# Second attention of a fused cross-attention program: last key tile packed to two value products a head

### Which function is being tuned?

```python
def _L1_xattn_ref(latents, context, Wq, Wk, Wv, Wo):     # 32 heads of 128, in 4 groups that share keys and values
    hidden_states = jnp.concatenate([context, latents], axis=1)        # 1601 + 256 = 1857 rows
    q = (latents @ Wq).reshape(b, q_len, N_KV_HEADS, N_GROUPS, HEAD_DIM)
    k = (hidden_states @ Wk).reshape(b, kv_len, N_KV_HEADS, HEAD_DIM)
    v = (hidden_states @ Wv).reshape(b, kv_len, N_KV_HEADS, HEAD_DIM)
    scores = jnp.einsum('bqhgd,bkhd->bhgqk', q, k) * scale
    attn = jax.nn.softmax(scores.astype(jnp.float32), axis=-1).astype(q.dtype)
    out = jnp.einsum('bhgqk,bkhd->bqhgd', attn, v)
    return out.reshape(b, q_len, N_HEADS * HEAD_DIM) @ Wo

x = x + _L1_xattn_ref(_layernorm(x, axis=-1), ctx_4096, L1_xattn_Wq, L1_xattn_Wk, L1_xattn_Wv, L1_xattn_Wo)
```

### What does the change do?

The 63 unused rows of the last tile take part of the work. In the tile's hi slot these rows hold the lo values of keys 0 to 62, and in the lo slot rows 0 to 64 hold the hi values again, followed by the lo values of keys 2 to 64. The hi weights are followed by a copy of the weights of keys 0 to 62, and the last two columns of the lo weights hold the hi weights of keys 63 and 64. One matmul of each slot with all 128 rows then gives the same sum as the three before. ScalarE makes the two small copies right behind the hi weights; the transposes wait for them. In the first attention the last value tile is stored by four DMAs in place of one.

```diff
+DUP = 128 - REST
+V_STORES = (32, 80)
...
+            def last_values(b):
+
+
+                to = v_scr[b].rearrange("h p (t s n) -> p h t s n", t=KT0, s=2)[:, :, KT0 - 1]
+                v = vst[:, 1, :, 0]
+                for s in range(2):
+                    sp.dma_start(to[0:REST, :, s, :], v[0:REST, :, 1, :]).then_inc(v_stored[1], 16)
+                sp.dma_start(to[REST:128, :, 1, :], v[0:DUP, :, 0, :]).then_inc(v_stored[1], 16)
+                sp.dma_start(to[REST:128, :, 0, :], v[REST - DUP:REST, :, 0, :]).then_inc(v_stored[1], 16)
+
             def value_stores(b, k):
                 t0, t1 = VPARTS[k]
                 sp.wait_ge(v_staged, b * len(VPARTS) + k + 1)
+                if t1 == KT0:
+                    last_values(b)
+                    return
...
                 G = u * GRP + h
                 sp.wait_ge(pv_done, G + 1)
-                sp.wait_ge(h_done, G * QT + q + 1)
+                sp.wait_ge(hi_packed, G * QT + q + 1)
                 sp.dma_start_transpose(pT[:, h % 2, 0:KT1, q * 128:(q + 1) * 128], hl[:, q, 0, :]).then_inc(t_done[q], 16)
+                sp.wait_ge(lo_packed, G * QT + q + 1)
                 sp.wait_ge(lo_done, G * QT + q + 3)
...
                 nc.scalar.activation(hl[:, q, 0, 0:NK], sc[:, q, :], ACT.Copy, scale=rs[:, q, 3:4]).then_inc(h_done, 1)
+                nc.scalar.activation(hl[:, q, 0, NK:NKA], sc[:, q, NK - LAST:NK - LAST + DUP], ACT.Copy,
+                                     scale=rs[:, q, 3:4]).then_inc(hi_packed, 1)
+                nc.scalar.activation(hl[:, q, 1, NKA - LAST + DUP:NKA], sc[:, q, NK - LAST + DUP:NK], ACT.Copy,
+                                     scale=rs[:, q, 3:4]).then_inc(lo_packed, 1)
...
-                    r = 128 if kt < KT1 - 1 else LAST
-                    v = [vb[0:r, e, kt, HD:2 * HD], vb[0:r, e, kt, 0:HD]]
-                    last = mm3(nc, turned, v, [pT[0:r, h % 2, s * KT1 + kt, :] for s in range(2)], kt == 0, kt == KT1 - 1)
+                    if kt < KT1 - 1:
+                        v = [vb[:, e, kt, HD:2 * HD], vb[:, e, kt, 0:HD]]
+                        mm3(nc, turned, v, [pT[:, h % 2, s * KT1 + kt, :] for s in range(2)], kt == 0, False)
                 if kt == KT1 - 1:
-                    last.then_inc(pv_done, 1)
+                    nc.tensor.matmul(turned, vb[:, e, kt, HD:2 * HD], pT[:, h % 2, kt, :], start=False, stop=False)
+                    nc.tensor.matmul(turned, vb[:, e, kt, 0:HD], pT[:, h % 2, KT1 + kt, :], start=False,
+                                     stop=True).then_inc(pv_done, 1)
```

More of the change, by code:

```diff
@@ L580, in _ @@
                 sp.wait_ge(s, 16 * (2 * NB + 1))
-            for s in v_stored:
-                sp.wait_ge(s, 32 * (NB + 1))
+            for n, s in zip(V_STORES, v_stored):
+                sp.wait_ge(s, n * (NB + 1))
             for s in w_stored:
@@ L621, in _ @@
                 act.sem_inc(s, 16)
-            for s in v_stored:
-                act.sem_inc(s, 32)
+            for n, s in zip(V_STORES, v_stored):
+                act.sem_inc(s, n)
             act.wait_ge(padded, 1)
@@ L699, in batch @@
                     if kt % 4 == 0:
-                        act.wait_ge(v_stored[kt // 4 % 2], 32 * (b + 1) + kt // 8 * 16)
+                        act.wait_ge(v_stored[kt // 4 % 2], V_STORES[kt // 4 % 2] * (b + 1) + kt // 8 * 16)
                     act.wait_ge(p_ready, p_at(b, "v", kt))
@@ L1255, in attention1 @@
         oT = sb("oT", [128, 2, 2, NTOK], fp16)
-        s_ready, nb_ready, e_done, r_ready, h_done, lo_done = (
-            sem(n) for n in ("s_ready", "nb_ready", "e_done", "r_ready", "h_done", "lo_done"))
+        s_ready, nb_ready, e_done, r_ready, h_done, lo_done, hi_packed, lo_packed = (
+            sem(n) for n in ("s_ready", "nb_ready", "e_done", "r_ready", "h_done", "lo_done", "hi_packed", "lo_packed"))
         t_done = [sem(f"t_done{q}") for q in range(QT)]
```

### What does the profiler show before the change?

One profiled execution on the slowest core, in us unless ns is written; L12 is line 12 of the kernel. 1 busy time (PEld: TensorE's weight loads), 2 busy tenths in 40 slices (PEclk: granted clock), 3 DMA queues, 4 the chain that ended last, 5 costly groups with the idle time before them and its releaser, 6 DMA issues. The chain is left out here.

```text
span 2384.3 us, 40123 instructions
## 1 busy us (share of the span) xinstructions
PE 2232.4 (94%) x14958; PEld 1439.8 (60%) x14958; DVE 1740.2 (73%) x2663; ACT 1308.2 (55%) x1963; POOL 363.4 (15%) x339
## 2 busy tenths in 40 slices
PE   6998989887699999998999999899999989999978
PEld 4444444433367666766676766667676667776655
DVE  5454545448588878887887888788778878888866
ACT  3232323225376666665666666566667656666631
POOL 2898888400000000000000000000000000000000
PEclk8999999999899999999999999999999999999998
DMA  9677788533599998999999899999989999998970
GB/s 262 232 211 252 208 273 218 174 99 70 156 181 168 167 182 145 190 195 195 168 168 186 143 194 195 195 165 170 186 142 187 198 191 165 175 189 153 160 129 36
DMA packets 1161877, 421.67 MB, mean 177 GB/s; under 512 B 1111506, under 2 KB 1113554, under 8 KB 1161682
## 3 DMA queue, kind: packets, MB, share of 16 engines
q1 hardware_dynamic: 1148290, 381.21, 81.5%
q0 software_dynamic: 10240, 33.56, 4.2%
q10 hardware_dynamic: 3152, 4.20, 0.5%
HBM read 98.52 MB, written 45.63 MB: 60 GB/s over the span
## 5 line engine op out<-in xcount | busy, mean ns | idle before, releaser
L1345 ACT ACTIVATE weights<-ps,row_max 128x1024 f32<-128x1024 f32 (+1 forms) x512 | 525.3, 1031 | 403.2 <-DVE row_max L1416 403.0
L1414 DVE TENSOR_REDUCE row_max<-ps 128x1 f32<-128x1024 f32 (+1 forms) x512 | 552.3, 1120 | 224.1 <-PE ps L60 224.1
L1395 DVE SCALAR_TENSOR_TENSOR weights<-weights,row_sum 128x1857 f16<-128x1857 f32 x256 | 550.0, 2148 | 31.9 <-ACT weights L1351 31.9
L1351 ACT ACTIVATE weights<-weights,row_sum 128x1857 f16<-128x1857 f32 x256 | 472.8, 1847 | 156.7 <-DMA weightsT<-weights 114.9
L58 PE MATMUL ps<-weightsT,values 128*128 128x256 f16 (+1 forms) x1920 | 523.7, 273 | 1.9 <-issue 1.8
L60 PE MATMUL ps<-weightsT,values 128*128 128x256 f16 (+1 forms) x1920 | 523.2, 273 | 0.0
L59 PE MATMUL ps<-weightsT,values 128*128 128x256 f16 (+1 forms) x1920 | 523.1, 272 | 0.0
L58 PE MATMUL ps<-keys,qT 128*128 128x512 f16 (+1 forms) x1024 | 373.8, 365 | 40.4 <-ACT weights L1345 28.6
L60 PE MATMUL ps<-keys,qT 128*128 128x512 f16 (+1 forms) x1024 | 372.0, 363 | 2.4 <-issue 2.4
L59 PE MATMUL ps<-keys,qT 128*128 128x512 f16 (+1 forms) x1024 | 372.4, 364 | 0.0
L1640 POOL TENSOR_TENSOR yhnd<-vend,mhalf 128x8 f32<-128x8 f32 x1 | 1.6, 1637 | 1687.2 <-DVE vend L91 1687.2
(11 more groups left out here) (263 smaller groups left out, 3404.6 us busy)
## 6 DMA issues: line engine op xcount, KB each, us to landing
values<-v_scr SPq DMA_DIRECT2D x16, 832.0 KB, 5.9
k_scr<-k_stage SPq DMA_DIRECT2D x16, 801.0 KB, 6.7
keys<-k_scr SPq DMA_DIRECT2D x16, 801.0 KB, 5.8
ctx_raw<-in_ctx_dram SPq DMA_DIRECT2D x12, 1024.0 KB, 13.5
v_scr<-v_stage SPq DMA_DIRECT2D x12, 1024.0 KB, 5.2
wp_raw<-in_L_xattn_Wq_dram POOLq DMA_DIRECT2D x32, 256.0 KB, 4.2
fp_raw<-in_L_ffn_w_up_dram SPq DMA_DIRECT2D x16, 512.0 KB, 5.1
wq_scr<-wp_spl POOLq DMA_DIRECT2D x32, 256.0 KB, 4.9
```

The lines of the kernel that those rows point to most:

```text
L1345: nc.scalar.activation(sc[:, q, o:o + w], scores_half(f), ACT.Exp, bias=mx[:, q, 2:3], scale=1.0 / (SQ * SX), accum_out=rs[:, q, f:f + 1]) ...
L1351: nc.scalar.activation(hl[:, q, 0, 0:NK], sc[:, q, :], ACT.Copy, scale=rs[:, q, 3:4]).then_inc(h_done, 1)
L1395: nc.vector.scalar_tensor_tensor(dst, src, scale, hi, ALU.mult, ALU.subtract).then_inc(done, 1)
L1414: last = nc.vector.reduce_max(mx[:, q, f:f + 1], scores_half(f), AX.X)
```

### What were the times without the change?

| what | value |
|---|---|
| median of 3 runs | 2383.72 us (2382.33 to 2386.28) |
| the profiled execution: its own time | 2386.08 us |
| the profiled execution: its span | 2384.3 us |
| TensorE (PE) busy | 2232.4 us, 94% |
| VectorE (DVE) busy | 1740.2 us, 73% |
| ScalarE (ACT) busy | 1308.2 us, 55% |
| 700 to 1000 us, in the second attention | PE 296.08, DVE 245.76, ACT 199.60 us of 300; clock 0.99 |
| store of four value tiles, `v_scr<-v_stage` | 1024.0 KB, 5.2 us to landing |

### What happened to the run time?

Change in run time: -0.32%.

The changed kernel took 2379.81 us (median of 19 runs), the kernel before 2389.05 us beside it (19 runs). The ratio is 0.9968, with a 95% interval of 0.9952 to 0.9983: 7.6 us less (0.0032 x 2389.05), between 4.1 and 11.5. The profiled execution of the changed kernel took 2374.52 us, its span 2372.7 us, which is 11.6 us under the profiled one of the kernel before: the traces tell where time went, and the many runs how much.

A forecast was written before the change was run, and what follows sets the result against it. TensorE was taken to set the pace in the second attention; 14 us saved, less 2 us for lengthened stalls and 1 us for stores, made 11 us less: 2372.5 us, range 2366 to 2383 us.

The forecast's parts named there:

- One matmul less a head: Second attention: removing one of 45 value matmuls from each of 128 heads saves 128 x 0.11 = 14 us.
- The small copies: Second attention: two activations, 0.4 us a half head, fit ScalarE's idle time except around loads; 2 us given back.
- the later start of the transpose: Around next unit and key group loads, a hi transpose 0.2 us later lengthens the stall; within the 2 us.
- The stores: Extra stores at the end of the first attention cost 1 us.
- The strongest way to the other side: Transposes' ring near TensorE's pace: 0.4 us in a third of 256 half heads costs 34 us, about 2404; slower: 0.09.

### Why the size was wrong: two small costs in places without slack

The change made the kernel 7.6 us faster (ratio 0.9968), and 11 were forecast. The direction was right and the time lay inside the range, but none of the three terms of the sum was measured at the size that was put in: that the gain came within a third of the forecast is luck, as a saving that was too small met costs that were too small. The outcome is made of a removed matmul that brings some 20 us, copies on ScalarE that take 8 to 11 back, and three more stores a batch that take 7.4 back. The medians of the parts, each measured alone, add up to about 5 us (22.5 less 10 less 7.4), inside the measured interval of 4.1 to 11.5.

**One matmul less a head: forecast at 14 us, measured at about 20.** The forecast took the step from one matmul to the next, 0.11 us and not the 0.27 us of its record, times 128 heads: 14 us. The step did vanish from the timeline. With the two matmuls alone, no copies and the old store, the kernel took 2365.41 us, ratio 0.9906 (0.9871 to 0.9941), so 22.5 us less and hardly under 14. The second attention was 19.6 us shorter in its trace, 1646.8 us in place of 1666.4. With the copies in place it took 1650.3, 1656.0 and 1658.2 us in three traces with two matmuls, and 1675.7 and 1676.2 in two with three, so every pair lies more than 14 us apart. The step was right, and what this term left out is that TensorE's stalls would shrink with the stream: six long stalls behind output projections took 28.9 us in the kernel before and 24.2 with the two matmuls alone, 4.6 of the 5.6 us beyond the steps. TensorE's whole wait for the exponentials fell less, from 28.6 to 26.3 us, as smaller waits grew. Why the long stalls are shorter stays open.

**The small copies: forecast at 2 us, measured at 8 to 11.** This is the first step that failed. The forecast divided ScalarE's total wait for the row maxima by its number, 1.65 us each, and let 0.4 us of copies vanish into it. The 0.4 us was right: 0.43 us from the hi weights to the next exponentials. The mean was the mistake: it hides the places without slack, and for those around late transposes, which the forecast did name, it gave back only 2 us. The cost arises where ScalarE has just waited for a late transpose and has no idle time left, and there the copies delay the exponentials that TensorE waits for. The copies also made such places more frequent: in 20 half heads of 256 ScalarE went into the exponentials without a wait, against 10. With only the copies added, to a tile that nothing waits for, the kernel took 2397.08 us, ratio 1.0035 (1.0016 to 1.0055), and TensorE's wait for the exponentials rose from 28.6 to 36.1 us. With the transposes waiting for the copies too the ratio was 1.0043 (1.0029 to 1.0058), and the second attention was as long within half a microsecond (1675.70 against 1676.17 us). So it is ScalarE's time that costs; the later start of the transpose, which the forecast had named as part of the price, adds nothing that shows. Two measured durations bear on the copies themselves: 332 ns for 63 columns and 281 ns for 2, while the next instruction starts 0.24 and 0.19 us after theirs. The Trainium skill, page "ScalarE: Activation LUTs", section "What ACT_TABLE_LOAD costs", states about 280 ns plus 0.833 ns a column for an activation with one operand that holds one number a row, and about 93 ns of overlap between activations back to back. Estimates worked out from these figures, 332 and 282 ns long and 0.24 and 0.19 us to the next start, agree with the trace.

**The stores: forecast at 1 us, measured at 7.4.** This is the second step that failed, as the forecast looked at the wrong place. It counted the stores once, at the end of the first attention. But they stand at the turn of every batch, in SyncE's queue, which works in order, ahead of the next batch's loads. Four stores held that queue for 4.12 us where one held it for 0.55 us, and in the changed kernel the weights behind them started to load at 176.23 us in place of 173.02. VectorE then waited 10.0 and 11.0 us for them in place of 7.9 and 7.8, and TensorE 29.5 us in place of 23.2 for the keys that stand behind in VectorE's order. The second attention started at 638.3 to 642.4 us in five traces with the one old store, and at 646.6 and 654.5 us in two with four stores at the turn. TensorE's granted clock does not tell these apart: from 100 to 600 us it was 0.96 with the change, 0.97 before, and 0.96 also with the two matmuls alone, where the second attention started at 641.2 us. With the stores alone added the kernel took 2394.68 us, ratio 1.0031 (1.0010 to 1.0052). With the same four stores issued later, ahead of a stretch in which the queue stood idle, the changed kernel took 2367.85 us, ratio 0.9913: 13 us under the change as made ((0.9968 - 0.9913) x 2389). They took 1.7 us of the queue there. The Trainium skill, page "DMA: Bandwidth & Descriptors", section "Issuing engines are not separate DMA queues", says that the sequencer's time to start a DMA is usually small beside the DMA itself. The one old store agrees, with 0.55 us of the queue and 5.8 us to landing. The four small stores in its place, with the same 256 KB between them, held the queue for 4.12 us. That moving them brought more than the 7.4 us that adding them cost fits a start of the second attention 6 us ahead of the kernel before (631.94 against 638.34 us), whose own last store stood at the turn as well; that share was not tried by itself.

**The strongest way to the other side** was a chain of transposes so near to TensorE's pace that the copies on it would cost 34 us. That chain was not what cost, as the copies that nobody waits for show; the cost came by ScalarE, at less than a third of that.

### What carries over to other kernels?

Price a small instruction by the places where its engine has no idle time, not by the mean of its waits: count how often the engine goes straight on, and ask what waits there. A DMA added to an in-order queue can delay what stands behind it, so read that queue at each point of the loop where the DMA is issued, and put a store that nobody needs soon ahead of a stretch in which the queue stands idle. When a change trades work between engines, time each part alone: here a saving of some 20 us and costs of some 10 and 7 us hid behind one difference of 7.6 us.

### What did the runs show that was not expected?

The same four stores held SyncE's queue for 4.12 us at the first turn of a batch and for 1.73 us (0.86 + 0.40 + 0.47) where they were moved to. Nearness of transposes does not tell the two cases apart: for two later batches the moved stores stood right behind 7.3 and 7.5 us of transposes and took 1.80 and 1.82 us. In each slow case the four stand right behind the store of four whole tiles, even at the end of the first attention, where they took 3.52 us in the changed kernel, and in none of the fast ones. That the large store ahead of them is the cause was not tried by itself.
